# Two row and result buffers in place of four for the second experts

## The edit

The count of row, goal and result buffers goes from four to two, and with it the count of slots in the loop's body; the loop still covers the first half of the slots. `y` keeps its four-part view of the same memory and uses two parts. The waits on the weights count by two slots, and the sums at the end of the phase have semaphores of their own.

```diff
-DEEP1 = 4
-FULL_QUADS = 8
+DEEP1 = 2
+FULL_QUADS = 16
...
-        y = adj.rearrange("p two t n -> p (two t n)").rearrange("p (j t d) -> p j t d", j=DEEP1, t=T)
+        y = adj.rearrange("p two t n -> p (two t n)").rearrange("p (j t d) -> p j t d", j=4, t=T)
...
-        s_sum, SUMMED = s_rows[0:DEEP], 16 * (E1 // DEEP1)
-        stored, STORED = s_rows[DEEP], SUMMED
+        s_sum, SUMMED = [sem(f"sum{j}") for j in range(DEEP)], 0
+        stored, STORED = sem("stored"), 0
...
-                act.wait_ge(s_up[h], 16 * (2 * q + j // 2 + 1))
+                act.wait_ge(s_up[h], 16 * (q + 1))
...
-                act.wait_ge(s_down[h], 16 * (2 * q + j // 2 + 1))
+                act.wait_ge(s_down[h], 16 * (q + 1))
```

## The program it belongs to

```python
def _L1_ffn_ref(x, gate_w, w1, w3, w2, sw1, sw3, sw2):
    E, K, CAP = 64, 2, 512
    ...
    top_scores, top_idx = jax.lax.top_k(scores, K)
    ...
    buf = jnp.zeros((E, CAP, d), dtype=xf.dtype).at[flat_e, pos].set(x_pairs, mode='drop')
    h = jax.nn.silu(jnp.einsum('ecd,edh->ech', buf, w1)) * jnp.einsum('ecd,edh->ech', buf, w3)
    y = jnp.einsum('ech,ehd->ecd', h, w2)
    ...
    routed = (y_pairs.reshape(-1, K, d) * top_scores[..., None].astype(xf.dtype)).sum(axis=1)
    shared = jax.nn.silu(xf @ sw1) * (xf @ sw3) @ sw2
    return (shared + routed).reshape(bs, slen, d)
```

## Where the time went without the edit

| | us |
|---|---|
| median of 3 runs | 2147.75 |
| lowest, highest | 2146.17, 2151.82 |
| profiled execution, own time | 2143.65 |
| its span in the profile | 2141.8 |
| TensorE busy in the span | 1905.1 |
| VectorE busy | 1482.6 |
| ScalarE busy | 1231.6 |
| GpSimd busy | 1041.8 |

### Its profile

The page is one execution under the profiler, slowest core; times in us unless marked ns, Lnnn a source line. Parts: engine busy times, 40 slices in busy tenths (PEclk is TensorE's granted clock), DMA queues, the critical chain, the costliest instruction groups (busy, mean ns, idle before and its releaser), DMA issues. The chain is left out here.

```text
span 2141.8 us, 37634 instructions
## 1 busy us (share of the span) xinstructions
PE 1905.1 (89%) x12098; PEld 1432.8 (67%) x12098; DVE 1482.6 (69%) x3283; ACT 1231.6 (58%) x1870; POOL 1041.8 (49%) x1229
## 2 busy tenths in 40 slices
PE   7999999983999999997899999998978888787796
PEld 6989998872888888885354444443435666677763
DVE  6777777753666666674798898988874455455559
ACT  4444444422666666665878878787852555465530
POOL 3355555533333333334556757767333565555530
PEclk9999999986999999997999999999988999899998
DMA  7454445114555555563333231233203544444469
GB/s 299 149 179 174 173 178 188 40 41 159 184 183 184 183 181 180 179 232 113 99 111 110 70 120 65 92 107 109 81 5 107 187 144 138 129 125 122 133 214 348
DMA packets 136792, 311.56 MB, mean 145 GB/s; under 512 B 36030, under 2 KB 66976, under 8 KB 132576
## 3 DMA queue, kind: packets, MB, share of 16 engines
q1 hardware_dynamic: 106144, 267.69, 36.8%
q0 software_dynamic: 30528, 42.37, 5.7%
HBM read 202.59 MB, written 147.56 MB: 163 GB/s over the span
## 5 line engine op out<-in xcount | busy, mean ns | idle before, releaser
L2066 DVE TENSOR_TENSOR c_att<-c_p_s,adj 128x1024 f32<-128x1024 f32 x256 | 300.7, 1216 | 60.8 <-PE c_p_s L1607 57.1
L1883 ACT ACTIVATE c_att<-c_att 128x1024 f32<-128x1024 f32 x256 | 268.8, 1056 | 121.0 <-DVE c_att L2066 113.6
L2428 POOL DMA_INDIRECT moe_y<-adj,d_goal x236 | 236.1, 1001 | 198.3 <-ACT adj L2390 131.7
L1183 POOL DMA_INDIRECT moe_y<-b_y,b_goal x144 | 162.5, 1128 | 317.7 <-DVE b_y L1242 283.2
L222 PE MATMUL b_p_y<-b_w2h,b_hh 128*128 128x256 f32 x576 | 168.4, 292 | 8.3 <-DVE b_hl L228 6.1
L659 POOL DMA_INDIRECT moe_in<-a_xn,a_rows x128 | 141.7, 1107 | 57.6 <-issue 36.6
L223 PE MATMUL b_p_y<-b_w2l,b_hh 128*128 128x256 f32 x576 | 160.2, 278 | 0.0
L224 PE MATMUL b_p_y<-b_w2h,b_hl 128*128 128x256 f32 x576 | 160.1, 278 | 0.0
L228 DVE TENSOR_TENSOR b_hl<-b_ht,b_hh 128x512 fp32r<-128x512 f32 (+1 forms) x160 | 101.6, 639 | 83.6 <-ACT b_ht L1397 68.6
L1566 POOL DMA_INDIRECT moe_in<-c_xn,c_rows x128 | 132.0, 1031 | 50.6 <-issue 37.1
L1620 PE MATMUL c_p_o<-c_att,c_xp 128*32 128x512 f32 x1024 | 140.7, 622 | 5.8 <-ACT c_att L1883 3.3
(11 more groups left out here) (290 smaller groups left out, 5751.3 us busy)
## 6 DMA issues: line engine op xcount, KB each, us to landing
b_w<-in_moe_w SPq DMA_DIRECT2D x80, 512.0 KB
moe_in<-b_zeros SPq DMA_DIRECT2D x65, 520.0 KB, 11.2
adj<-in_adj SPq DMA_DIRECT2D x32, 1024.0 KB, 6.2
d_xin<-moe_in SPq DMA_DIRECT2D x38, 520.0 KB
b_xin<-moe_in SPq DMA_DIRECT2D x32, 520.0 KB, 5.3
c_g<-moe_y SPq DMA_DIRECT2D x32, 512.0 KB
moe_y<-c_zeros SPq DMA_DIRECT2D x32, 512.0 KB
d_w<-in_moe_w SPq DMA_DIRECT2D x64, 256.0 KB
```

Of the source, the lines that this page charges most:

```text
L1183: pool.indirect_dma_start(out=m["moe0_y"], out_offset=bass.IndirectOffsetOnAxis(ap=goal[:, h, t:t + 1], axis=0), in_=y[:, h, t, :], in_off ...
L1883: act.activation(part, part, ACT.Tanh).then_inc(att_ready, 1)
L2066: dve.tensor_tensor(att[:, u % 2, 2 * c:2 * c + 2, :], p_s[:, 2 * c:2 * c + 2, :], adj[:, h, u % T, :].unsqueeze(1).broadcast_to([P, 2, N] ...
L2428: pool.indirect_dma_start(out=m["moe1_y"], out_offset=bass.IndirectOffsetOnAxis(ap=goal[0:n, j, t:t + 1], axis=0), in_=y[0:n, j, t, :], in ...
```

## Expected

A ring through the goal copy and landed scatters was taken to bound each slot: forty-two rings of 12.2 us and twenty of 10 make about 712 us for 409, 300 more, plus 15 for stalls: 2465 us, 2400 to 2560.

## Timing with the edit

Run time went up by 12.5%.

The changed kernel takes 2419.48 us (median of 8 runs, 2417.53 to 2421.83) against 2149.69 us before (8 runs): a ratio of 1.1253, 95% interval 1.1235 to 1.1271, or 270 us more.

What follows compares the result with a forecast made beforehand.

Steps and rivals of the forecast that it cites:

- ring: In each slot, from one goal copy to the next, steps that cannot overlap, 12.2 us with four scatters.
- low part: VectorE's low part of the hidden rows, right behind the goal copy, put at 0.69 us a slot.
- landing: From the end of a slot's last scatter to the next goal copy, put at 2.02 us from one row.
- Four of five terms: Five terms, 12.2 us a slot: low part, row split to gating product, then to first scatter, four scatters, landing.
- From row split to gating product: VectorE's stretch from the row split to the gating product of the next slot, put at 2.07 us.
- from there to the first scatter: From the gating product through ScalarE's rounding and the eviction to the first scatter, put at 2.64 us.
- four scatters: A slot's scatters on GpSimd, four of 0.98 us with 0.30 between, put at 4.82 us.
- Stalls, put at 15 us: Added to the whole: stalls like the 3.44 us before a gating product that fall into the ring.
- rings with four scatters: Slots of four tiles, counted as forty-two rings of 12.2 us each.
- rings with three scatters: The last twenty slots, with three tiles: 10 us each, one scatter and 0.9 of narrower tiles less.
- TensorE and row loads: TensorE's work and the row loads, with one buffer pair, finish inside the 12 us and should not add.
- way to the other side: Scatters land early enough to hide, slots take 5.35 us, end near 2080 us; over 0.3% faster given 0.03.

## Looking back

### Why the prediction was right, and the term that was too long

**The main cause.** Forecast were 2465 us, 2400 to 2560, and measured 2419 us. The change let the copy of the scatter goals of slot e+1 wait for the landed scatter of slot e-1, one slot back, and VectorE makes that copy before work on which the scatter of slot e depends. One slot's work closes to a ring of 11.48 us in place of 7.1 us (14.2 us for two slots before). With the goals alone in two buffers the kernel took 2421 us against 2419 us for the whole change; with only rows and results in two buffers it took 2157 us against 2150 before. So the goals account for the loss.

**The ring was forecast, and it is what the chip does.** The forecast named the copy, the low part, the next splits, the gating product, the rounding, the eviction, the scatters and their landing (from the end of a slot's last scatter to the copy that waits for it) as steps that can't overlap. In the changed kernel's timeline they follow each other in this order and add up to the period. The wait of the copy for scatters went from 1.1 us in two places to 477.8 us in 62. With the fourth scatter of a slot left out the period fell to 10.16 us, by one scatter.

**Four of five terms had the right size.** From row split to gating product 2.07 us was forecast and 2.06 measured, from there to the first scatter 2.64 and 2.63, four scatters 4.82 and 4.84, and the low part with the copy ahead of it 0.69 and 0.68. All were read from rows in which the work still overlapped with other slots. That this did not spoil them is worth noting: durations and hand-overs kept, only the waits changed.

**The step that failed in size is the landing.** It was taken as 2.02 us from the end of a scatter to the copy that it released, and it measured 1.27 us here and 1.20 to 1.29 us in 52 of the 62 rings. Over all 62, one stalled landing counted with the stalls, that is about 45 us, as much as the distance between the forecast 2465 us and the measured 2419 us. That the two agree so closely is luck: three smaller errors nearly cancel. Stalls, put at 15 us, came to 6; the rings with four scatters were 44 and not 42 as counted, about 4 us more; and the 5.75 us between the first two copies, which wait for no scatter, were not in the sum. The 2.02 us were one row, one of only two such waits before the change. Why that landing was longer was not tested. That GpSimd went straight on with more scatters there and rests in the ring does not explain it by itself: with the copy moved one slot later landings of 1.23 to 1.30 us stand beside scatters that follow within 0.4 us, and the 57 waits of that run range from 1.22 to 4.23 us. What also differs, and is not shown to be the cause, are the loads: around the 2.02 us SyncE issued a row load 1.86 us before the scatter's end and a weight load 0.35 us behind it, while in the ring the last load is issued 5.57 us before the last scatter starts.

The Trainium skill, in "DMA: Bandwidth & Descriptors", section "Anatomy of one DMA — SWDGE (gpsimd) path", puts a fixed cost of about 2.0 us on such a transfer, most of it for the receipt that the last byte has landed, plus its bytes over 436 GB/s; for the 128 KB of a tile that is an estimate of 2.3 us. The trace agrees in the ring: the copy starts 2.26 us after the start of the last scatter, and 2.14 to 2.27 us in 52 of 62 rings. In the row behind the 2.02 us it was 3.00 us.

**The rings with three scatters, put at 10 us, took less.** They measured 9.55 us early (copies at 2169.65 and 2179.20 us), 9.14 us later (2226.25 and 2235.39 us) and 8.87 us at the end. The shorter landing is most of this too.

**Most of the 15 us added for stalls fell away.** The idle time of about 3.4 us before every second gating product, seen before the change, is not in the ring. Two slots of the changed kernel took 1.9 and 4.2 us longer than their neighbours, 6 us in all; in the second the landing took 5.46 us.

**TensorE and row loads were rightly left off the sum.** TensorE waited 88.8 us for rows in the changed kernel, inside the time that the ring leaves free. Its granted clock in the last phase fell from 0.93 to 0.76, a mix of the levels 2.4 and 1.2 GHz, with TensorE idle between the slots; its busy time rose from 1905 to 2001 us, and that does not show in the period, as the sum of the ring has no TensorE step in it.

**The way to the other side did not come.** It was that scatters land early enough to hide behind 5.35 us slots, for about 2080 us. They can't start before the work that waits for the copy. The short loop body had no part: with the goals alone in two buffers and a body of four slots the time was the same within 0.1%. What the short body would be worth without the ring was not tried.

### What to carry to other kernels

Before a buffer count is halved, look for what its wait stands in front of: follow the freed-by signal (here the landed scatter) back to whether it depends on work that the waiting engine does later in program order. If it does, the wait closes a ring, and the period is the plain sum of its steps, to be read from the rows of the old trace, and a step that varies, as the landing did, from more than one row. Moving the waiting instruction one slot later (with the row load put behind the weight loads) brought 2421 us back to 2146 us with the same two goal buffers. The Trainium skill, in "Trainium Kernel Development and Optimization", section "Best Practices", advises "Double-buffer for performance". Here two deep was nearly enough for rows and results (0.4% slower) and cost 12.7% for the goals. So count depth in slots between the wait and the work it waits for.

### What the runs showed of the hardware that was not expected

- The landing of an indirect scatter, from the end of its instruction to the copy that it released, was 1.20 to 1.29 us in 52 of 62 waits of the changed kernel, 1.44 to 1.58 in nine early ones and 5.46 once. With two goal buffers and the copy one slot later it ranged from 1.22 to 4.23 us. Whether GpSimd goes on does not decide it by itself; in that run a slot's last scatter, the next slot's first and the copy that waited for the former, 1.28 us behind its end:

```profile
1797.35 0.98 POOL L2434 DMA_INDIRECT moe_y<-adj,d_goal  x1 [0.30 <-issue]
1798.73 0.98 POOL L2434 DMA_INDIRECT moe_y<-adj,d_goal  x1 [0.40 <-ACT adj L2396]
...
1799.61 0.17 DVE L2483 COPY d_goal<-d_xin 128x4 uint32<-128x4 uint32 x1 [2.82 <-DMA moe_y<-adj,d_goal]
```

- VectorE's idle time of about 3.4 us before every second gating product, 3.44 us at 1767.91 us of the kernel before, is also in the run with only rows and results in two buffers. The timeline of that run, the last two scatters of a slot and the gating product:

```profile
1766.27 1.09 POOL L2432 DMA_INDIRECT moe_y<-adj,d_goal  x1 [0.30 <-issue]
1767.66 0.98 POOL L2432 DMA_INDIRECT moe_y<-adj,d_goal  x1 [0.30 <-issue]
...
1770.00 0.69 DVE L2494 TENSOR_TENSOR d_ht<-d_gate,d_p_h 128x512 f32<-128x512 f32 x1 [3.50 <-PE d_p_h L224]
```

It ends 1.36 us after the last scatter's end (1768.64 to 1770.00), close to a landing, though the program has no such wait at that place; where the ring keeps the scatters of two slots apart it is gone (0.4 us in all in the changed kernel). What holds VectorE there was not tested and stays open.
